# Token statistics turned by TensorE, half of h built during the FFN, and V of the first block issued before the second block's transposes

## What was changed

The three token statistics (mean and two reciprocal roots, 16 columns each) were scattered from SBUF to DRAM scratch by three strided GpSimd transfers during the fourth attention unit. They are now transposed by TensorE at the end of the third unit, copied by VectorE and stored in one transfer of 48 rows. Of the eight units of h, four are still built beside the output projection; the other four are built in FFN steps 1 to 12, in other buffers, and stored to scratch by four transfers each. VectorE's normalization of the fourth block of rows moves behind the low half of the third; the V projections of the first block go ahead of the transposes of the second, with ScalarE's order to match. Some waits and buffer places change with these.

```diff
@@ -122,6 +125,7 @@
 
 
 NST = 2 * NSUB
+HSTEP = {1: 4, 4: 5, 7: 6, 10: 7}
 
 
 def fin_step(g):
...
             a = 2 * PO_O[kind] + o
             return HB[:, a:a + n]
 
+        def hx(n, o, w):
+
+            return rw(XD_O[n % 2] + o, w) if n < 4 else rx(ZA_O + o, w)
+
+        def h_op(n):
+
+            if n < 4:
+                a = HB[:, 7168 * n:7168 * n + 7168]
+                return a[:, 0:1536], a[:, 1536:3584], a[:, 3584:5120], a[:, 5120:7168]
+            return (HB[:, 2 * XH_O:2 * XH_O + 1536], WB[:, 2 * TH_O:2 * TH_O + 2048],
+                    HB[:, 2 * XH_O + 1536:2 * XH_O + 3072], XB[:, 2 * ZA_O:2 * ZA_O + 2048])
+
...
@@ -428,6 +446,10 @@
             load_x_rows(3)
             for u in range(NU):
                 p, b = divmod(u, 4)
+                if u == 3:
+                    sync.wait_ge(rcp, 1)
+                    sync.dma_start(out=st_sc.rearrange("k (i r) -> (k i) r", r=P),
+                                   in_=RW[0:48, RS_O:RS_O + P]).then_inc(st2, 16)
                 if u >= 1:
                     keep_prep(u - 1)
                 if u + 1 < NPAIR:
...
@@ -464,12 +486,10 @@
                         for kind in range(2):
                             sync.wait_ge(plo[kind], NPAIR)
                         sync.wait_ge(dd, NU)
-                        sync.wait_ge(st2, 48)
-                    else:
-                        sync.wait_ge(hmu, 4)
+                        sync.wait_ge(st2, 16)
                     for j in range(3):
                         sync.dma_start(
-                            out=rw(XR_O + 1024 * j, 1024),
+                            out=rw(XR_O[H] + 1024 * j, 1024),
                             in_=st_sc[j:j + 1, 1024 * H:1024 * H + 1024]
                             .partition_broadcast(P)).then_inc(hrl, 16)
                 if n == 0:
...
+                elif n < 4:
                     sync.wait_ge(hlo, n - 1)
-                d = XD_O[n % 2]
+                elif n > 4:
+                    sync.wait_ge(hos, 64 * (n - 4))
                 src = xt.rearrange("(j k r) t -> k r j t", j=2, k=4)[k]
...
                 H, k = divmod(n, 4)
                 sync.wait_ge(h2x, n + 1)
-                sync.dma_start(out=r_sc[H, k], in_=rw(XD_O[n % 2] + 2048, 2048)
-                               ).then_inc(h2s, 16)
+                sync.dma_start(out=r_sc[H, k], in_=hx(n, 2048, 2048)).then_inc(h2s, 16)
+
+            def keep_h(n):
+
+                sync.wait_ge(hlo, n + 1)
+                o = 0
+                for a, w in zip(h_op(n), (1536, 2048, 1536, 2048)):
+                    sync.dma_start(out=h_sc[n - 4][:, o:o + w], in_=a).then_inc(hos, 16)
+                    o += w
 
...
             load_h(1)
             keep_2x(0)
-            for n in range(8):
-                if n + 1 < 8:
+            for j in range(2):
+                sync.wait_ge(pst[0][j], 16 * (NPAIR // 2))
+            for n in range(4):
+                if n + 1 < 4:
                     keep_2x(n + 1)
-                if n >= 4:
+                if n + 2 < 4:
+                    load_h(n + 2)
+                if n >= 2:
                     sync.wait_ge(hlo, n + 1)
-                    sync.dma_start(out=h_sc[n - 4], in_=XB[:, 7168 * (n % 2):7168 * (n % 2) + 7168]
-                                   ).then_inc(hos, 16)
-                if n + 2 < 8:
-                    load_h(n + 2)
-                if n >= 6:
-                    for j in range(2):
-                        sync.wait_ge(pst[0][j], 16 * (NPAIR // 2))
-                    load_w1(n - 6)
+                    sync.wait_ge(h2s, 16 * 4)
+                    load_w1(n - 2)
 
             def load_w2(g):
...
@@ -527,6 +554,8 @@
             def load_2x(H, k):
 
                 nt, blk = z_tile(k)
+                if k == 0:
+                    sync.wait_ge(h2s, 16 * 4 * (H + 1))
                 if 16 * H + k >= 1:
                     sync.wait_ge(zxa, 16 * H + k)
                 o = 512 * (2 * blk + nt // 4)
...
@@ -557,12 +586,17 @@
 
             for j in range(2):
                 sync.wait_ge(pst[1][j], 16 * (NPAIR // 2))
-            sync.wait_ge(h2s, 16 * 8)
             sync.wait_ge(wod, 32)
             load_w2(0)
             load_w2(1)
             for g in range(NST):
                 H, i = divmod(g, NSUB)
+                if g in HSTEP:
+                    if HSTEP[g] > 4:
+                        keep_h(HSTEP[g] - 1)
+                    load_h(HSTEP[g])
+                if g == 13:
+                    keep_h(7)
                 if g == 4:
                     for j in range(4):
                         sync.wait_ge(sst[j], 16 * 8)
...
@@ -590,6 +624,8 @@
                 if g + 2 < NST:
                     sync.wait_ge(ypd, 7 * (g + 1))
                     load_w1(g + 2)
+                if g - 1 in HSTEP:
+                    keep_2x(HSTEP[g - 1])
                 if g == NST - 3:
 
                     sync.wait_ge(fps, 16 * 16)
...
@@ -667,19 +698,12 @@
                 for ci in SPLIT[u]:
                     split_lo(ci)
                 p_sums(u)
-                if u == 3:
-                    gpsimd.wait_ge(rst, 4)
-                    with nc.allow_non_contiguous_dma(reason="token statistics to rows"):
-                        for k in range(3):
-                            gpsimd.dma_start(
-                                out=st_sc[k].rearrange("(i r) -> r i", r=P),
-                                in_=SR[:, 16 * k:16 * k + 16]).then_inc(st2, 16)
             p_lo(NU - 1)
             h_sub(0)
             h_sub(1)
-            for n in range(8):
+            for n in range(4):
                 h_lo(n)
-                if n + 2 < 8:
+                if n + 2 < 4:
                     h_sub(n + 2)
...
@@ -703,6 +727,10 @@
                                          ).then_inc(fpo, 1)
                 for q in range(1, 4):
                     y_lo(g, q)
+                if g in HSTEP:
+                    h_sub(HSTEP[g])
+                if g - 2 in HSTEP:
+                    h_lo(HSTEP[g - 2])
             for e in list(range(12)) + [12, 14]:
                 nt, blk = z_tile(e)
                 z = zt(1, nt, blk)
...
@@ -864,50 +892,53 @@
...
-                    m = rw(XR_O + 2048 + 512 * j, 512).unsqueeze(1).broadcast_to([P, 2, TB])
-                    inst = vector.tensor_tensor(t, t, m, ALU.mult)
-                    if j == 1:
-                        inst.then_inc(hmu, 1)
+            def h_rows(n):
+                a = hx(n, 512, 1024).rearrange("r (j t) -> r j t", j=2)
+                b = hx(n, 0, 3072).rearrange("r (j w) -> r j w", j=2)[:, :, 0:512]
+                return a, b
+
+            def h_2x(n, j):
+
+                vector.wait_ge(hsb, 2 * n + j + 1)
+                m = rw(XR_O[n // 4] + 1024 + 512 * j, 512).unsqueeze(1).broadcast_to([P, 2, TB])
+                inst = vector.scalar_tensor_tensor(
+                    hx(n, 2048 + 1024 * j, 1024).rearrange("r (j t) -> r j t", j=2),
+                    h_rows(n)[j], 2.0, m, ALU.mult, ALU.mult)
+                if j == 1:
+                    inst.then_inc(h2x, 1)
+
+            def h_mul(n, j):
+                m = rw(XR_O[n // 4] + 2048 + 512 * j, 512).unsqueeze(1).broadcast_to([P, 2, TB])
+                t = h_rows(n)[j]
+                inst = vector.tensor_tensor(t, t, m, ALU.mult)
+                if j == 1:
+                    inst.then_inc(hmu, 1)
+
+            def h_affine(n):
                 vector.drain()
                 for j in range(2):
-                    kt = k + 4 * j
...
@@ -941,13 +972,24 @@
                 if nu < NU:
                     min_k(nu)
                     max_k(nu)
-                if u == 0:
-                    row_norm(3)
                 o_lo(u)
                 if u < 2:
                     x_lo(u + 2)
-            for n in range(8):
-                h_unit(n)
+                if u == 0:
+                    row_norm(3)
...
+                if u == 2:
+                    vector.wait_ge(rsd, 1)
+                    vector.tensor_copy(RW[0:48, RS_O:RS_O + P], bank(6, 0, P)[0:48, :]
+                                       ).then_inc(rcp, 1)
+            for n in range(4):
+                for j in range(2):
+                    h_2x(n, j)
+                vector.drain()
+                for j in range(2):
+                    h_mul(n, j)
+                h_affine(n)
+                h_xlo(n)
+                h_sums(n)
 
             def z_add(s, k):
 
...
@@ -958,8 +1000,8 @@
                 src = bank(3 + zi % 5)
                 vector.wait_ge(zd, zi + 1)
                 if s % NSUB == 0:
-                    if zi == 0:
-                        vector.wait_ge(hos, 16 * 4)
+                    if zi == 16 * NSUB:
+                        vector.wait_ge(hos, 64 * 4)
                     vector.tensor_scalar(z, src, 1.0, b2s[:, nt:nt + 1], ALU.mult, ALU.add
                                          ).then_inc(zev, 1)
                 else:
...
@@ -1013,6 +1055,21 @@
```

(120 more changed lines are left out.)

## The program it belongs to

```python
xn = layernorm(x, eps=1e-5)                       # no gain, no offset
q, k, v = xn @ Wq.T, xn @ Wk.T, xn @ Wv.T         # D = 1024, 16 heads of 64
qf, kf = softplus(q) + 1e-6, softplus(k) + 1e-6
# causal linear attention, a running sum over the 2048 tokens of a row
out_t = (qf_t @ sum_s<=t kf_s v_s^T) / (qf_t . sum_s<=t kf_s + 1e-6)
s = out @ Wo.T
h = layernorm(xn, eps=1e-5) * gamma + beta
w1, w2 = dequant(fc1_q, fc1_scales), dequant(fc2_q, fc2_scales)  # groups of 128 rows, F = 4096
z = silu(h @ w1 + b1) @ w2 + b2
y = x + s * silu(xn + 0.5 * z)
```

## The kernel as it stood

| what | value |
|---|---|
| median of three timed runs | 2547.13 us (2382.16 to 2585.31) |
| profiled execution, its own time | 2394.73 us |
| its span, slowest core | 2393.2 us (cores 2353.9 to 2393.2) |
| TensorE matmul busy | 2181.3 us, 91% |
| VectorE, ScalarE, GpSimd busy | 1083.6, 524.9, 647.2 us |
| DMA | 324.33 MB, mean 136 GB/s |

### Profiler output for the unedited kernel

The page is one execution under the profiler, slowest core; times in us unless marked ns, Lnnn a source line. Parts: engine busy times, 40 slices in busy tenths (PEclk is TensorE's granted clock), DMA queues, the critical chain, the costliest instruction groups (busy, mean ns, idle before and its releaser), DMA issues.

```text
span 2393.2 us, 33298 instructions; the slowest of 8 cores (2353.9 to 2393.2 us)
## 1 busy us (share of the span) xinstructions
PE 2181.3 (91%) x11728; PEld 1158.7 (48%) x11728; DVE 1083.6 (45%) x1695; ACT 524.9 (22%) x762; POOL 647.2 (27%) x429
## 2 busy tenths in 40 slices
PE   3889399999999988863999999999999999999997
PEld 2556267667667653321444444444444444444443
DVE  6634233543543544664344444443434444444447
ACT  2232132333333421211211111111111111211112
POOL 1033244543553743342101110111112222221113
PEclk9889699999999999986999999999999999999999
DMA  6139986785886896647312231312532333422153
GB/s 179 36 97 146 124 218 145 195 208 147 208 210 165 200 261 179 149 131 201 130 73 97 76 111 62 110 54 97 154 115 83 133 126 130 146 92 106 49 163 115
DMA packets 98194, 324.33 MB, mean 136 GB/s; under 512 B 9456, under 2 KB 16880, under 8 KB 96496
## 3 DMA queue, kind: packets, MB, share of 16 engines
q1 hardware_dynamic: 93280, 313.78, 47.5%
q10 hardware_dynamic: 4608, 8.39, 1.0%
q0 software_dynamic: 144, 0.02, 0.0%
HBM read 236.15 MB, written 86.01 MB: 135 GB/s over the span
## 4 chain that ended last, share of the span: by engine, by line
PE 76%; DMA 8%; DVE 5%; DVEq 2%; another core or an unknown queue 2%; ACT 2%; issue 2%; POOL 2%; SPq 1%; POOLq 0%; ACTq 0%
PE PS L1243 23%; PE PS L1244 23%; PE PS L1245 23%; DMA RW<-xt 4%; PE PS L1341 2%; DMA w_sc<-RH 2%; PE PS L1348 1%; DVEq L882 1%; PE PS L1305 1%; PE PS L1325 1%; DMA RW<-w_sc 1%; DMA RW<-wv 1%; PE PS L1395 1%; PE PS L1313 1%
## 5 line engine op out<-in xcount | busy, mean ns | idle before, releaser
L1243 PE MATMUL PS<-RW,RX 128*128 128x512 bf16 (+1 forms) x1536 | 529.7, 345 | 2.2 <-ACT RH L1084 1.8
L1244 PE MATMUL PS<-RW,RX 128*128 128x512 bf16 (+1 forms) x1536 | 529.5, 345 | 0.0
L1245 PE MATMUL PS<-RW,RX 128*128 128x512 bf16 (+1 forms) x1536 | 529.3, 345 | 0.0
L967 DVE TENSOR_TENSOR RX<-PS,RX 128x512 f32<-128x512 f32 x360 | 248.8, 691 | 418.8 <-PE PS L1245 418.4
L690 POOL TENSOR_TENSOR RW<-RW 128x512 bf16<-128x512 f32 x128 | 151.8, 1188 | 915.9 <-ACT RW L1219 915.9
L1243 PE MATMUL PS<-RH,RW 128*128 128x512 bf16 x896 | 340.6, 380 | 25.6 <-DMA RW<-w_sc 25.6
L1243 PE MATMUL PS<-RX,RW 128*128 128x512 bf16 x768 | 300.6, 391 | 55.0 <-ACT RH L1112 50.0
L1244 PE MATMUL PS<-RH,RW 128*128 128x512 bf16 x896 | 340.6, 380 | 0.0
L1245 PE MATMUL PS<-RH,RW 128*128 128x512 bf16 x896 | 340.4, 380 | 0.0
L1213 ACT ACTIVATE RW<-RW,b1s 128x512 f32<-128x512 f32 x128 | 92.3, 721 | 958.2 <-DVE RW L987 958.2
L1244 PE MATMUL PS<-RX,RW 128*128 128x512 bf16 x768 | 300.2, 391 | 0.0
(11 more groups left out here) (111 smaller groups left out, 2128.8 us busy)
## 6 DMA issues: line engine op xcount, KB each, us to landing
RW<-w_sc SPq DMA_DIRECT2D x32, 1792.0 KB, 10.8
RX<-w_sc SPq DMA_DIRECT2D x32, 1024.0 KB, 6.6
RW<-fq SPq DMA_DIRECT2D x47, 512.0 KB, 11.1
RW<-fs SPq DMA_DIRECT2D x47, 512.0 KB, 13.4
w_sc<-RH SPq DMA_DIRECT2D x20, 896.0 KB, 7.7
w_sc<-RW SPq DMA_DIRECT2D x12, 896.0 KB, 5.9
w_sc<-RH SPq DMA_DIRECT2D x20, 512.0 KB, 6.7
RH<-fq SPq DMA_DIRECT2D x17, 512.0 KB, 8.2
```

Source lines behind the costliest of these rows:

```text
L967: vector.tensor_tensor(z, src, z, ALU.add).then_inc(zev, 1)
L1243: tensor.matmul(out, lh, rh_, start=start, stop=False)
L1244: tensor.matmul(out, lh, rl, start=False, stop=False)
L1245: return tensor.matmul(out, ll, rh_, start=False, stop=stop)
```

## A guess before measuring

TensorE was taken to set the time, with no gap at full clock from 1200 to 1800 us. The terms summed as 2393 - 43 - 70 - 8 + 15 = 2287 us; the forecast was 2285 us, range 2235 to 2440.

## Measured

| | before | after |
|---|---|---|
| median of the timed runs, us | 2464.64 (2375.69 to 2585.31, 4 runs) | 2305.09 (2263.97 to 2707.23, 4 runs) |
| profiled execution, slowest core's span | 2393.2 us (cores from 2353.9) | 2262.4 us (cores from 2239.8) |
| TensorE matmul busy | 91% | 96% |

What follows compares the result with a forecast made beforehand.

Steps and rivals of the forecast that it cites:

- the scatter: Statistics scattered to DRAM by element: TensorE waits 43.1 us for VectorE's L800; a transpose and one store win about 43 us.
- the projection: Output projection: waits of 50.0 us for ScalarE's L1112 and 25.6 us for first FFN weights all but go, about 70 us.
- the first V: Transposes early on: 96 half-width V matmuls, about 10 us, fill part of 22.5 us of waits, winning about 8 us.
- the FFN: FFN steps 4, 7, 10: store, load and doubled-input tile in series on SyncE's queue cost 5 us each, 15 in all.
- The way to a slower kernel: FFN steps 2 to 13 each idle TensorE 17 us, 204 us against 121 won, about 2476 us; chance of slower 0.05.

## Looking back

### Why the prediction was right

The forecast was 2285 us, a sum of 2287 from a span of 2393: minus 43 for the scatter, minus 70 for the projection, minus 8 for the first V, plus 15 for the FFN. The two runs of the change took 2264 and 2265 us, and the slowest core's span fell from 2393.2 to 2262.4 us. The main cause of the gain is that two stalls of TensorE are gone: one of 43.1 us while token statistics were scattered element by element, and waits of 75.6 us in the output projection, beside which all of h was built. The two stretches fell by 46.3 and 74.5 us, of 130.6 in all.

**The scatter.** It was taken from TensorE's one wait of 43.1 us in a stretch with busy DMA engines that moved little; on the profile's core before, they were busy for 0.93 of 225 to 274 us at 30 GB/s. The stretch from the fourth to the ninth attention unit went from 148.5 to 102.2 us, and back to 142.6 when the scatter alone was put back: 40.4 of the 46.3 us. The wait reached TensorE through ScalarE, which follows its program order. Before, ScalarE stood from 226 to 274 us ahead of the conversion of the next Wq, whose load had not landed:

```profile
ACT RW L1043 <- DMA RW<-wq: 48.0, 1, 48.0
```

The softplus of K comes behind it in ScalarE's order, VectorE's L800 needs that, and the scores need L800. Adding the scatter of one statistic of three to the new kernel cost 14.1 us against 40.4 us for all three, so the cost grows with what is scattered. Whether by the 4-byte element or by the transfer, and whether such a transfer on SyncE's queue would cost the same, was not tried. The transfers were on GpSimd's queue (q0), the loads that suffered on SyncE's (q1): with the three scattered, what the core's DMA moved fell from 82 to 272 GB/s to 7 to 54 GB/s for 35 us. Of the engines' time from 200 to 270 us on core 5 (packets, MB, share) the profile puts nearly all down to the loads:

```profile
q1 hardware_dynamic: 1380, 5.13, 96.3%
q0 software_dynamic: 144, 0.02, 0.9%
```

and with the change

```profile
q1 hardware_dynamic: 4431, 16.30, 85.2%
```

A packet of the loads took 0.78 us in the mean beside the scatter (0.963 of 16 engines' 70 us over 1380) and 0.22 us without it. "Issuing engines are not separate DMA queues" in DMA: Bandwidth & Descriptors of the Trainium skill says that transfers issued from different engines share the same DMA engines, and "Rules for kernel authors" there that a strided last dimension becomes one descriptor per element; the trace agrees with the first, by these loads, and 14.1 us for 2048 elements and 40.4 us for 6144 fit the second, though no run here counts descriptors. The term was 3 us too small: after the stall, matmuls first ran at half clock, 0.43 us each until 285.7 us and 0.22 from there (240 to 300 us had a mean granted clock of 0.63 on the profile's core before, and 0.97 on the same core after).

**The projection.** The forecast took nearly all of two waits, 50.0 us for ScalarE's copies and 25.6 us for the first FFN weights, and allowed 5 us for what would stay. The stretch to the first FFN matmul fell by 74.5 us in the median of the cores, from 251.5 to 177.0, and to 247.6 again with all eight units put back beside the projection, with waits of 53.4 and 24.4 us. One wait of 1.0 us is left. The sum did not count the clock: on the core of the profile before, the stretch 900 to 1130 us, in which TensorE kept stopping, had a mean granted clock of 0.84, and 666 matmuls were busy for 155.23 us where 144 would do at 0.216; beside the projection after, the same core had 0.99. On that core the stretch fell by 89 us (263.2 to 173.9), of which the waits explain 75.6 and the slower matmuls, by this estimate, about 11. Fewer units and a slower call of them both count: with four units called at the old pace of one every three groups TensorE waited 11.6 to 19.3 us again and the stretch took 196.4 us.

**The first V.** The term was 8 us, for V matmuls that fill waits in the transposes of the second block. The first part, to the fourth unit's scores, fell from 201.0 to 191.5 us on the cores that kept their clock, but with the old V order put back alone it took 196.2 us: the order is 4.7 us of it, and 3 us at the end. So the total fits by luck and its cause was half named; the rest lies in the other moves in the first units, none of them tried alone. On the slowest core, which the time goes by, nothing shows that the V order pays: the run with the old order took 2251.5 us, less than the 2264 and 2265 us of the change, because none of its cores was held at a lower clock there (last section).

**The FFN, the term that was wrong.** 15 us were charged for VectorE's wait for the doubled-input tile, behind a store and a load in SyncE's queue, in steps 4, 7 and 10. The wait is there, as forecast: 29.1 us in all, 10.4 us at the longest, the first ending 27 us into step 4 (on core 5 at 1139.2 us, with step 4 at 977.5 + 84 x 0.216 + 540 x 0.216 = 1112.3). TensorE lost nothing by it; the FFN took 1261.2 us after 1262.3. The five banks of second-layer tiles carry TensorE for about 10.3 us, as the run with each stored unit of h written twice showed: waits of 13.2, 12.5 and 15.3 us there let 2.9, 2.2 and 4.9 us through, and the FFN grew by 13.3 us. The estimate had the wait right and put the charge on the wrong side of that edge.

**The way to a slower kernel** was that each of the 12 steps with a piece of a unit would idle TensorE by a load's 17 us. It did not come: TensorE shows one wait of 1.0 us from the first FFN matmul to 1500 us, and VectorE's waits for data from DRAM there, 29.1 us in all, stayed within the banks.

**What is not explained by the terms.** In the trace after, the slowest core ended about 17 us behind the median of the six fastest. It lost that before the fifth unit, at a lower granted clock; see the last section. The forecast took its waits from one core, the slowest before (core 5), and that core fell from 2393.2 to 2239.8 us, by 153 us where the sum had 106. Another core is the slowest after, so the time shows only 131 of it. That the forecast came within 23 us owes something to luck: the terms were too careful by more than that on the core they were read from, and a fall of the clock that nobody forecast took part of the difference away.

### What to carry to other kernels

Read a stall together with what the DMA moved in it: here engines that were busy for 0.93 of a stretch and moved 30 GB/s were at a scatter of 4-byte elements, and the sufferers were loads on another queue. A transpose on TensorE and one store in rows took its place, and 40 us of stall went. Work that is longer than the stage it hides behind is worth splitting over the next stage, if that stage's engines have room, and an in-order engine that also empties PSUM must meet its data no sooner than it is there. A wait put on the engine that empties PSUM is free up to the time that the spare banks hold; count that time before charging for it, and note how near the edge the change ends (here a wait of 10.4 us where about 10.3 are hidden).

### What the runs showed of the hardware that was not expected

Two cores of the profiled execution after, 6 and 7, ran the stretch from about 80 to 240 us at a lower clock than the other six. The same 120 us on core 6, the slowest (PE busy, ..., granted clock, DMA share, GB/s):

```profile
120.00:240.00 120.00, 112.67 (x633) 73.68 (x640) 49.48 (x91) 31.79 (x48) 39.40 (x24) 0.75 0.56 149
```

and on core 5 of the same die:

```profile
120.00:240.00 120.00, 112.70 (x766) 76.08 (x765) 59.24 (x119) 39.72 (x57) 50.29 (x32) 0.94 0.65 188
```

The busy time is the same and a sixth fewer matmuls were done. Part of the stretch is free of the half clock on both cores. There core 6 was granted 0.81 and core 5 full speed:

```profile
175.00:195.00 20.00, 19.91 (x133) 14.42 (x132) 5.47 (x13) 2.96 (x6) 2.86 (x4) 0.81 0.97 252
175.00:195.00 20.00, 19.80 (x146) 13.70 (x145) 8.54 (x19) 6.15 (x9) 5.05 (x5) 1.00 0.41 116
```

From 245 us on core 6 had full speed again. The fifth unit's scores start at 228.1 and 224.5 us on cores 6 and 7 and at 208.0 to 210.9 on the six others. The lower clock came in pairs of cores: in the executions with one statistic scattered cores 2, 3, 6 and 7, with ScalarE's early calls cores 0, 1, 6 and 7, with all units of h beside the projection cores 2 and 3, with the doubled stores cores 6 and 7. It came on none of the eight cores of the execution with the V order put back, of the one with the scatter put back, or of the kernel before. So of the six kernels with the first V ahead five show it in their traces, and of the two with the old order neither. That points to the denser start, but whether it brings the lower clock on stays open; one trace of each is too little to tell.
